# A time mix with its scan as a backbone and the neighbouring batches' other parts in pieces beside it

## The chip, the core and the metric

One core of one Trainium2 chip. The metric is the device time of one execution in microseconds, as the median over runs.

## The reference

The input is a batch of 4 sequences of 512 positions and 512 features in float32. Four layers follow each other: two cross attentions with a feed-forward of 2048, one cross attention with shared keys and values, and an RWKV-like time mix. Only the last one and the norm ahead of it are touched. Its core, for 32 heads of 16 features:

```
xxx = einsum(tanh((xa + sx * maa_x) @ maa_w1), maa_w2)
xm = xa + sx * (maa_stack + xxx)
w = exp(-exp(time_decay + tanh(xw @ td_w1) @ td_w2))
r, k, v, g = xr @ Wr.T, xk @ Wk.T, xv @ Wv.T, silu(xg @ Wg.T)
a = k_t[..., :, None] * v_t[..., None, :]
out = einsum('bhi,bhij->bhj', r_t, u * a + s)
s = a + w_t[..., :, None] * s
```

Here xa is the layer norm of x and sx the difference to the position before. The out of each head is normalised, multiplied by g and Wo and added to x. A feed-forward with its own position difference follows: x + sigmoid(xr2 @ Wfr.T) * (relu(xk2 @ Wfk.T) squared @ Wfv.T).

## The kernel before, in words

The layers run one after the other, each in blocks of its own with its own instruction streams per engine; `out_norm` (L1396) ends the third layer and leaves x in SBUF as `x_res`. `time_mix_block` (L1530) then does one batch at a time (the loops over b are loops of the program), in three stages.

Projections (L1652 to L1698, TensorE; L1765 to L1796, ScalarE; L1839 to L1844, GpSimd; L1895 to L1903, VectorE). Layer norm, transposes to feature-major, the low-rank part `maa1` and its five mixings `mix_in`, each added to by VectorE (L1903) and GpSimd (L1844), then the matrices k, w (two low-rank steps and two exponentials), v, r, g by feature tiles of 128. All matmuls are float32, two instructions each.

Scan (L1702 to L1723). For each feature tile ft (8 heads of 16 features on 128 partitions) the state has 16 rows j per head. For each j TensorE spreads v_j over the head's partitions with a 128x128 matrix of zeros and ones (L1714, L1715: rounded v and the rest), VectorE multiplies by k (L1919) and runs the recurrence along the 512 positions as one scan instruction (L1925), GpSimd multiplies by r (L1857), and TensorE sums over the head into row j of the output (L1723). Four buffers each of a, state and product go round; the spread of step j + 4 waits for the product with k of step j.

Rest (L1727 to L1756). Mean and variance of the heads by a matmul with `heads`, a reciprocal and a root of 128x512 per tile (L1942, L1815), gate, Wo, second layer norm, feed-forward. All eight weight matrices are loaded once. `store_stream` writes x at the end, 4 MB at once.

Of the kernel before, what the change touches and what calls it, by code (L numbers as in the profile page):

```python
# [11 lines left out]
P = 128  # L12
# [1383 lines left out]
def out_norm(nc, name, dram, x_res, spill):  # L1396

    with ExitStack() as ctx:
# [26 lines left out]
        s_xn, s_mul, s_end = sem("x_normalised"), sem("gamma_applied"), sem("x_final")  # L1425
        block = ctx.enter_context(nc.Block())

        @block.sync
        def _(sp):
# [97 lines left out]
VEC3 = ("ln1_w", "ln1_b", "ln2_w", "ln2_b", "maa_x", "maa_k", "maa_w", "maa_v", "maa_r", "maa_g", "decay", "u", "gn_w", "gn_b", "ffn_k", "ffn_r")  # L1527


def time_mix_block(nc, dram, x_res):  # L1530
# [5 lines left out]
    SLOTS = 23  # L1536
    N = 16
    NB = 4
    LAG = 3
    with ExitStack() as ctx:  # L1540
# [6 lines left out]
        bank = [ctx.enter_context(nc.psum_tensor(f"mix_bank{i}", [P, 512], F32)) for i in range(8)]  # L1547
        ident = sb("ident", [P, P])
        spread = sb("spread", [P, N, P], F32R)
        gather = sb("gather", [P, N, P])  # L1550
        heads = sb("heads", [P, P])
        w_maa1 = sb("w_maa1", [P, FT, 5 * 32])
        w_maa2 = sb("w_maa2", [P, 4, D])
        w_maa2g = sb("w_maa2g", [32, D])
        w_td1 = sb("w_td1", [P, FT, 64])
        w_td2 = sb("w_td2", [64, D])
        w_big = sb("w_big", [P, 8, FT, D])
        W = {name: w_big[:, i, :, :] for i, name in enumerate(("k", "v", "r", "g", "o", "fk", "fr", "fv"))}
        vec = sb("vec", [P, dram["vec"].shape[1]])
        column = {name: (lambda i: (lambda ft: vec[:, 4 * i + ft:4 * i + ft + 1]))(i) for i, name in enumerate(VEC3)}  # L1560
        xn = sb("xn", [P, QT, D])
        xa = sb("xa", [P, FT, T + 1])
        mixed = [sb(f"mixed{i}", [P, FT, T]) for i in range(2)]
        spread_raw = mixed[1].rearrange("p a (b m) -> p (a b) m", m=P)

        v_hi = sb("v_hi", [P, T], F32R)
        v_lo = sb("v_lo", [P, T], F32R)
        sx = xn
        lora = sb("lora", [P, T])
        act_t = {name: sb(f"{name}_t", [P, FT, T]) for name in NAMES}  # L1570

        lora_w = act_t["g"][0:64, 0, :]
        lora_g = act_t["g"][0:32, 1, :]
        s0 = sb("s0", [P, FT, N])
        before = sb("before", [P, B, 2, FT])

        a_j = [mixed[1][:, i, :] for i in range(NB)]
        state = [xa[:, i, :] for i in range(NB)]
        y_j = [xn[:, i, :] for i in range(NB)]
        spread_bank = [bank[i][:, :] for i in (6, 7, 0, 1)]  # L1580
        bonus = lora
        stats = sb("stats", [P, QT, 6])
        mv = sb("mv", [P, QT, 2])
        rstd = sb("rstd", [P, QT, 1])
        power = sb("power", [P, QT, 1])
        og = mixed[0]
        kk = act_t["r"]
        gate = act_t["k"]

        LOADS = 9 * 16  # L1590
        s_const = sem("const_loaded")
        s_big = [sem(x) for x in ("w_key_loaded", "w_mix_loaded", "w_rest_loaded")]
        s_spread, s_vhi, s_vlo = sem("spread_ready"), sem("v_high_ready"), sem("v_low_ready")
        s_first = sem("first_loaded")
        s_xn, s_tp, s_xa, s_sx, s_z = (sem(x) for x in ("xn_ready", "turned", "xa_ready", "sx_ready", "z_ready"))
        s_pp, s_pev = sem("projected"), sem("projection_copied")
        s_xx = sem("mix_ready")
        s_mix = sem("mixed_ready")
        s_vb, s_a = sem("v_spread"), sem("a_ready")
# [8 lines left out]
        s_hm = sem("head_mean")  # L1608
        pass_by = {e: sem("pass_" + e) for e in ("pe", "act", "dve", "pool", "sp")}
        block = ctx.enter_context(nc.Block())  # L1610

        @block.sync
        def _(sp):
            def load(signal, *pairs):
# [458 lines left out]
```

## Time and profile before

| | us |
|---|---|
| median of 3 runs (5561.89 to 5585.83) | 5567.97 |
| the profiled execution | 5556.47 |
| its span, first to last instruction | 5554.70 |

The profile is that of one execution. A window gives the busy time of each engine with the number of instructions, then TensorE's granted clock (1 is 2.4 GHz) and the share of the DMA engines; a group of instructions by line gives its count, the time that it covers, the mean of one, and the idle time of its engine before it. PE is TensorE, DVE VectorE, ACT ScalarE, POOL GpSimd, SP SyncE.

### The profile page before, as it was taken

The numbers are of one execution on the slowest core, as the hardware profiler recorded it, in microseconds if no ns is written. First come the engines' busy times: TensorE is split into PE (matmuls) and PEld (weight loads), VectorE is DVE, ScalarE is ACT, GpSimd is POOL, SyncE is SP. The second block draws the span as 40 slices with busy tenths as digits, with TensorE's granted clock in tenths as the row PEclk, the third lists the DMA queues.
The fourth block names the chain that finished last, engine by engine and source line by source line (L and its number), as shares of the span: only waits on it lengthen the run. The fifth ranks groups of instructions, "written<-read, shape, count | busy, mean of one in ns | idle before, by whom it ended". The sixth has DMA issues, their size and how long they took to land. (4 is left out here: it accounts for less than half of the span.)

```text
span 5554.7 us, 77072 instructions
## 1 busy us (share of the span) xinstructions
PE 4667.1 (84%) x27936; PEld 2917.8 (53%) x27936; DVE 3255.4 (59%) x4583; ACT 2308.9 (42%) x3559; POOL 1864.0 (34%) x1671
## 2 busy tenths in 40 slices
PE   8995899879967999699789999998676876867866
PEld 7884444358853443588667777776332332323322
DVE  2112777545436776355278888886558277285284
ACT  2112577722224777232278888886111111101101
POOL 1104577744335776444410000001332142141240
PEclk9997899989987999899899999999898988988898
DMA  5443333123223332222311111111200000000000
GB/s 209 151 150 112 95 107 92 56 94 99 87 77 106 92 104 64 84 91 94 108 53 34 48 29 48 29 30 57 94 0 0 0 0 0 0 0 0 0 0 30
DMA packets 207180, 350.68 MB, mean 63 GB/s; under 512 B 34192, under 2 KB 77584, under 8 KB 204272
## 3 DMA queue, kind: packets, MB, share of 16 engines
q1 hardware_dynamic: 206832, 345.88, 19.6%
q8 instruction: 238, 3.90, 0.3%
q14 instruction: 110, 0.90, 0.1%
HBM read 247.18 MB, written 98.57 MB: 62 GB/s over the span
## 5 line engine op out<-in xcount | busy, mean ns | idle before, releaser
L730 DVE CUSTOM_DVE_ANT_0 at_unused<-at_score,at_mask 128x1024 f32<-128x1024 f32 x512 | 606.9, 1215 | 293.5 <-PE at_score L556 236.4
L711 ACT ACTIVATE at_probs_t<-at_flat,at_key_bias 128x512 f32<-128x512 f32 x1024 | 648.2, 684 | 265.0 <-PE at_flat L574 251.2
L642 POOL TENSOR_TENSOR at_pair<-at_probs_t 128x512 f32<-128x512 f32 x512 | 641.3, 1285 | 159.6 <-ACT at_probs_t L711 148.8
L1037 DVE CUSTOM_DVE_ANT_0 at_probs<-at_score,at_mask 128x1024 f32<-128x1024 f32 x512 | 617.2, 1220 | 106.0 <-PE at_score L888 79.8
L903 PE MATMUL at_half<-at_ident,at_probs 128*128 128x128 f32 x4096 | 564.4, 282 | 58.3 <-issue 44.3
L996 ACT ACTIVATE at_probs<-at_probs,at_low 128x1024 f32<-128x1024 f32 x512 | 594.1, 1161 | 0.2 <-DVE at_low L1037 0.2
L903 PEld LDWEIGHTS at_half<-at_ident,at_probs 128*128 128x128 f32 x4096 | 449.2, 143 | 186.1 <-DVE at_probs_t L1027 95.1
L1723 PE MATMUL mix_bank<-mix_xn,mix_gather 128*128 128x512 f32 x512 | 335.8, 749 | 208.1 <-POOL mix_xn L1857 207.7
L1925 DVE TENSOR_TENSOR_SCAN mix_xa<-mix_w_t,mix_s,mix_mixed 128x512 f32<-128x512 f32 x256 | 463.6, 1816 | 0.0
L574 PE MATMUL at_flat<-at_q_st,at_k_st 128*128 128x512 f32 x1024 | 422.2, 454 | 31.6 <-ACT at_probs_t L711 18.3
L1857 POOL TENSOR_TENSOR mix_xn<-mix_r_t,mix_xa 128x512 f32<-128x512 f32 x256 | 314.4, 1230 | 367.0 <-PE mix_bank L1723 234.9
L992 ACT COPY at_probs_t<-at_half 128x512 f32<-128x512 f32 x608 | 347.8, 589 | 159.3 <-PE at_half L903 152.0
L556 PE MATMUL at_score<-at_k_st,at_q_st 128*128 128x512 f32 x1024 | 313.9, 424 | 72.7 <-ACT at_ident_r L694 45.7
L574 PEld LDWEIGHTS at_flat<-at_q_st,at_k_st 128*128 128x128 f32 x1024 | 173.2, 188 | 379.0 <-ACT at_probs_t L711 226.0
L1027 DVE COPY at_probs_t<-at_half 128x512 f32<-128x512 f32 x416 | 285.8, 687 | 85.8 <-PE at_half L903 84.1
L981 POOL COPY at_v<-at_v_all 128x128 f32<-128x128 f32 x32 | 9.3, 293 | 967.9 <-PE at_head_out L918 967.9
L1295 ACT ACTIVATE ff_hid<-ff_half,ff_vec 128x512 f32<-128x512 f32 x128 | 88.3, 690 | 524.1 <-PE ff_half L40 524.1
L1808 ACT ACTIVATE mix_xa<-mix_s 128x1 f32 x256 | 50.1, 202 | 594.0 <-POOL mix_xn L1857 594.0
L918 PE MATMUL at_head_out<-at_probs_t,at_v 128*32 128x128 f32 x8192 | 277.5, 276 | 0.0
L556 PEld LDWEIGHTS at_score<-at_k_st,at_q_st 128*128 128x128 f32 x1024 | 196.2, 199 | 151.9 <-DMA at_key_u<-in_mask_t 46.5
L1723 PEld LDWEIGHTS mix_bank<-mix_xn,mix_gather 128*128 128x128 f32 x512 | 89.5, 215 | 354.3 <-POOL mix_xn L1857 348.6
L583 PE MATMUL at_head_out<-at_probs_t,at_v 128*32 128x512 f32 x2048 | 272.7, 604 | 0.0
(246 smaller groups left out, 9004.6 us busy)
## 6 DMA issues: line engine op xcount, KB each, us to landing
at_k_st<-spill_k SPq DMA_DIRECT2D x384, 128.0 KB, 2.6
at_q_st<-spill_q SPq DMA_DIRECT2D x576, 64.0 KB, 2.2
ff_w_fc<-in_w_fc SPq DMA_DIRECT2D x128, 256.0 KB, 2.6
ff_w_pr<-in_w_pr SPq DMA_DIRECT2D x128, 256.0 KB, 2.9
spill_k<-kv_k_hi SPq DMA_DIRECT2D x72, 256.0 KB, 2.0
spill_k<-kv_k_lo SPq DMA_DIRECT2D x72, 256.0 KB, 2.3
spill_v<-kv_v_st SPq DMA_DIRECT2D x72, 256.0 KB, 2.0
at_v<-spill_v SPq DMA_DIRECT2D x32, 512.0 KB, 4.4
```

Of the source, the lines that this page charges most:

```text
L556: last = pe.matmul(buffer(n, t)[:, 512 * s:512 * s + 512], q_st[n % 3][:, j, qt * P:qt * P + P], k_st[n % 3][:, j, 512 * s:512 * s + 512], ...
L574: pe.matmul(flat[j % 2][:, :], k_st[n % 3][:, j, kt * P:kt * P + P], q_st[n % 3][:, j, :], start=True, stop=True).then_inc(s_flat, 1)
L642: last = pool.tensor_tensor(pair[(4 * n + kp) % 3][:, j, :], probs_t[2 * kp % 4][:, j, :], probs_t[(2 * kp + 1) % 4][:, j, :], ALU.add)
L711: act.activation(probs_t[k % 4][:, j, :], flat[j % 2][:, :], ACT.Exp, bias=key_bias[:, col:col + 1], scale=-1.0).then_inc(s_exp, 1)
L730: dve.tensor_tensor_reduce(out=unused[t % 2][:, :], in0=buffer(n, t)[:, :], in1=mask[b % 2][:, :], scale=1.0, scalar=3.0e38, op0=ALU.add, ...
L903: last = pe.transpose(half[s][:, c * P:c * P + P], probs[t % RING][:, (4 * s + c) * P:(4 * s + c + 1) * P], ident[:, :])
L992: act.copy(probs_t[t // HPG % 2][:, t % HPG, 4 * s:4 * s + 4, :].rearrange("p a b -> p (a b)"), half[s][:, :]).then_inc(s_pta, 1)
L996: act.activation(probs[t % RING][:, :], probs[t % RING][:, :], ACT.Exp, bias=low[m % 2][:, t:t + 1], scale=-1.0).then_inc(s_exp, 1)
L1037: dve.tensor_tensor_reduce(out=probs[t % RING][:, :], in0=score[:, t % 2, :], in1=mask[b % 2][:, t // HPG, :], scale=1.0, scalar=3.0e38, o ...
L1723: pe.matmul(bank[5][:, :], gather[:, j, :], y_j[j % NB], start=(j == 0), stop=(j == N - 1)).then_inc(s_yu, 1)
L1857: pool.tensor_tensor(y_j[j % NB], act_t["r"][:, bass.ds(ft, 1), :].rearrange("p a t -> p (a t)"), state[j % NB][:, 0:T], ALU.mult).then_in ...
L1925: dve.tensor_tensor_scan(state[i % NB][:, 1:T + 1], per_ft("w"), a_j[i % NB], s0[:, bass.ds(ft, 1), i:i + 1].rearrange("p a j -> p (a j)") ...
```

## The change

`time_mix` takes the place of `time_mix_block` and `store_stream`. `out_norm` stores x to DRAM per batch, and the new block loads it from there, twice per batch (once for the first norm, once to add to), and stores each batch by itself. All batches are written out without program loops.

The scan is the backbone: 64 state rows per batch in 16 quads of four. Beside the backbone of batch b, each engine's queue takes pieces of the projections of batch b + 1 and of the rest of batch b - 1, and TensorE and ScalarE those of the gates g of batch b. `Beside` holds generators that name the slot (0 to 63, one per state row) from which their next piece is due; ScalarE, VectorE and GpSimd take due pieces after each row, TensorE after each quad, at 4q + 3. The order of each queue is fixed when the program is written. All side matmuls use two PSUM banks in turn (`use`): a third result waits until the first has been taken. Banks: four `wide` for the spread, `got` for the output, `extra` for the bonus, two for the side.

Slots of the pieces on TensorE: g 1, 5, 6, 10; mean 0; var 4; back (the inverse deviation to all partitions) 9; o 16, 17, 20, 21; turn c 30; fk 36, 37, 40, 41; fr 42, 44, 45, 46; fv 54, 56, 57, 58; turn a 8; maa1 18; mix 0 to 4 at 22, 24, 43, 53, 60; k 25, 26, 28, 29; td1 32; td2 33; v 48, 49, 50, 52; r 61. Takers: turn a on ScalarE 10, 10, 11, 11; back on VectorE 11, 11, 12, 12; o on VectorE 20, 20, 23, 24; mix on VectorE 24 and 25, 27 and 28, 44 and 45, 54 to 56, 62 and 63; k on ScalarE 27, 28, 30, 30; r on ScalarE 63.

Spread: v and its output are laid out by quarters (Wv, Wg and Wo are permuted on the host), so that the four rows of a quad are spread by four matmuls of 32 rows each, at four row positions of the array; the head sums of four rows go by four matmuls of 32 output columns each, at four column positions. The variance is kept in 32 partitions per tile, so one square root of 128x512 and four reciprocals of 128x128 serve a batch. The position differences move from VectorE to GpSimd, by tiles; scaling by maa_x and ffn_r, the normalising and the feed-forward's square to ScalarE; adding the feed-forward to x to GpSimd. Each weight matrix (1 MB) is loaded anew per batch into two buffers in turn; a load waits until the matrix two before is used up.

The core of the diff:

```diff
                 sp.dma_start(o_f[b % 2][:, :, :], spill["o"][b].rearrange("g p t -> p g t")).then_inc(s_o[b % 2], 16)
+            for b in range(B):
+                sp.wait_ge(s_end, QT * (b + 1))
+                sp.dma_start(spill["x"][b], x_res[:, b, :, :]).then_inc(s_x, 16)
+            sp.wait_ge(s_x, 16 * B)
...
+class Beside:
+
+
+    def __init__(self, *pieces):
+        self.pending = [[next(p, None), p] for p in pieces]
+
+    def take(self, slot):
+        while True:
+            due = [w for w in self.pending if w[0] is not None and w[0] <= slot]
+            if not due:
+                return
+            first = min(due, key=lambda w: w[0])
+            first[0] = next(first[1], None)
+
+
...
-        bank = [ctx.enter_context(nc.psum_tensor(f"mix_bank{i}", [P, 512], F32)) for i in range(8)]
+        wide = [ctx.enter_context(nc.psum_tensor(f"mix_wide{i}", [P, T], F32)) for i in range(4)]
+        got = ctx.enter_context(nc.psum_tensor("mix_got", [P, T], F32))
+        extra = ctx.enter_context(nc.psum_tensor("mix_extra", [P, T], F32))
...
+            weights += ([("g", b)] * (b < B) + [("o", b - 1)] * has_c + [("k", b + 1)] * has_a + [("fk", b - 1), ("fr", b - 1)] * has_c
+                        + [("v", b + 1)] * has_a + [("fv", b - 1)] * has_c + [("r", b + 1)] * has_a)
...
+            def use(what, b, i):
+
+                n = len(taken)
+                who = TAKER.get(what, "act")
+                takes[who] += 1
+                number[what, b, i] = n
+                taken.append((who, takes[who]))
+                if n >= 2:
+                    pe.wait_ge(s_took[taken[n - 2][0]], taken[n - 2][1])
+                return bank[n % 2]
+
...
+            def spread_quad(b, q):
+
+                m, n = FT * b + q // 4, QUADS * b + q
+                if q % 4 == 0:
+                    pe.wait_ge(s_vhi, m + 1)
+                    pe.wait_ge(s_vlo, m + 1)
+                for jj in range(4):
+                    if n:
+                        pe.wait_ge(s_a, 4 * (n - 1) + jj + 1)
+                    row = slice(32 * jj, 32 * jj + 32)
+                    pe.matmul(wide[jj][:, :], spread[row, q % 4, :], v_hi[row, :], start=True, stop=False, tile_position=(32 * jj, 0))
+                for jj in range(4):
+                    row = slice(32 * jj, 32 * jj + 32)
+                    pe.matmul(wide[jj][:, :], spread[row, q % 4, :], v_lo[row, :], start=False, stop=True, tile_position=(32 * jj, 0)).then_inc(s_sp, 1)
+
+            def gather_quad(b, q):
+
+                m, n = FT * b + q // 4, QUADS * b + q
+                pe.wait_ge(s_y, 4 * n + 4)
+                if q % 4 == 0 and m:
+                    pe.wait_ge(s_og, m)
+                for jj in range(4):
+                    last = pe.matmul(got[32 * jj:32 * jj + 32, :], gather[:, q % 4, :], y_j[jj][:, :], start=(q % 4 == 0), stop=(q % 4 == 3),
+                                     tile_position=(0, 32 * jj), skip_group_check=True)
+                last.then_inc(s_g, 1)
+
+            def bonus_heads(m):
+                pe.wait_ge(s_ruk, m + 1)
+                if m:
+                    pe.wait_ge(s_bm, m)
+                pe.matmul(extra[:, :], heads[:, :], ruk[:, :], start=True, stop=True).then_inc(s_bh, 1)
...
+            Beside(projections(0)).take(END)
+            for b in range(B):
+                side = Beside(gates(b), *([rest(b - 1)] if b else []), *([projections(b + 1)] if b + 1 < B else []))
+                spread_quad(b, 0)
+                for q in range(QUADS):
+                    if q:
+                        gather_quad(b, q - 1)
+                    if q + 1 < QUADS:
+                        spread_quad(b, q + 1)
+                    if q % 4 == 2:
+                        bonus_heads(FT * b + q // 4)
+                    side.take(4 * q + 3)
+                gather_quad(b, QUADS - 1)
+                side.take(END)
+            Beside(rest(B - 1)).take(END)
...
+            def weight():
+                n = len(started)
+                started.append(n)
+                if n >= 2:
+                    sp.wait_ge(s_summed, summed(*weights[n - 2], FT - 1))
+                sp.dma_start(w_big[n % 2][:, :, :], dram["big"][:, W_ROW[weights[n][0]]]).then_inc(s_w[n % 2], 16)
...
+            def high(m):
+                if m:
+                    act.wait_ge(s_sp, 16 * m)
+                act.wait_ge(*took("v", m // FT, m % FT))
+                act.copy(v_hi[:, :], act_t[m // FT % 2]["v"][:, m % FT, :]).then_inc(s_vhi, 1)
+
+            def first_state(n, jj):
+
+                b, ft, j = n // QUADS, n % QUADS // 4, 4 * (n % 4) + jj
+                if n:
+                    act.wait_ge(s_y, 4 * (n - 1) + jj + 1)
+                act.activation(state[jj][:, 0:1], s0[:, b, ft, j:j + 1], ACT.Copy).then_inc(s_s0, 1)
+
...
+                for q in range(QUADS):
+                    m, n, ft = FT * b + q // 4, QUADS * b + q, q // 4
+                    if q % 4 == 1:
+                        pool.wait_ge(s_ru, m + 1)
+                        pool.tensor_tensor(ruk[:, :], ruk[:, :], k[:, ft, :], ALU.mult).then_inc(s_ruk, 1)
+                    if n:
+                        pool.wait_ge(s_g, n)
+                    for jj in range(4):
+                        pool.wait_ge(s_st, 4 * n + jj + 1)
+                        pool.wait_ge(s_s0, 4 * n + jj + 1)
+                        pool.tensor_tensor(y_j[jj][:, :], r[:, ft, :], state[jj][:, 0:T], ALU.mult).then_inc(s_y, 1)
+                        side.take(4 * q + jj)
+                    if q % 4 == 2 and ft + 1 < FT:
+                        low(m + 1)
...
+            for b in range(B):
+                side = Beside(*([rest(b - 1)] if b else []), *([projections(b + 1)] if b + 1 < B else []))
+                t = act_t[b % 2]
+                dve.wait_ge(*took("r", b, FT - 1))
+                for q in range(QUADS):
+                    m, n, ft = FT * b + q // 4, QUADS * b + q, q // 4
+                    for jj in range(4):
+                        dve.wait_ge(s_sp, 4 * n + jj + 1)
+                        if n:
+                            dve.wait_ge(s_st, 4 * (n - 1) + jj + 1)
+                        dve.tensor_tensor(a_j[jj][:, :], wide[jj][:, :], t["k"][:, ft, :], ALU.mult).then_inc(s_a, 1)
+                    if q % 4 == 0 and q:
+                        finish(m - 1)
+                    if q % 4 == 3:
+                        bonus(m)
+                    for jj in range(4):
+                        j = 4 * (q % 4) + jj
+                        if q == 0 and jj == 0:
+                            dve.wait_ge(s_dec, FT * (b + 1))
+                        dve.wait_ge(s_a, 4 * n + jj + 1)
+                        if n:
+                            dve.wait_ge(s_y, 4 * (n - 1) + jj + 1)
+                        dve.tensor_tensor_scan(state[jj][:, 1:T + 1], t["w"][:, ft, :], a_j[jj][:, :], s0[:, b, ft, j:j + 1], ALU.mult, ALU.add).then_inc(s_st, 1)
+                        side.take(4 * q + jj)
+                finish(FT * b + FT - 1)
+                side.take(END)
...
+    time_mix(nc, mix, spill, out)
```

## Rows read from the trace of the kernel before

**Rows 1.** The page: busy time, share of the span and instructions of each engine.
```profile
PE 4667.1 (84%) x27936; PEld 2917.8 (53%) x27936; DVE 3255.4 (59%) x4583; ACT 2308.9 (42%) x3559; POOL 1864.0 (34%) x1671
```

**Rows 2.** Windows by stage: length, each engine's busy us, clock, DMA share, GB/s.
```profile
4354.00:4471.00 117.00, 98.54 (x216) 40.32 (x216) 24.93 (x38) 20.99 (x34) 23.93 (x21) 0.89 0.00 0
...
4471.00:4650.00 179.00, 121.49 (x264) 50.24 (x264) 156.40 (x140) 14.51 (x68) 83.92 (x68) 0.89 0.00 0
...
4650.00:4750.00 100.00, 71.42 (x160) 32.38 (x160) 47.18 (x59) 19.88 (x28) 1.02 (x1) 0.84 0.00 0
...
4354.00:4750.00 396.00, 291.45 (x640) 122.93 (x640) 228.52 (x236) 55.38 (x129) 108.87 (x90) 0.87 0.00 0
```

**Rows 3.** Groups by line, time mix: count | busy us, mean ns | idle before.
```profile
L1925 DVE TENSOR_TENSOR_SCAN mix_xa<-mix_w_t,mix_s,mix_mixed 128x512 f32<-128x512 f32 x256 | 463.6, 1816 | 0.0
...
L1755 PE MATMUL mix_bank<-mix_w_big,mix_r_t 128*128 128x512 f32 x128 | 55.6, 592 | 0.0
...
L1844 POOL TENSOR_TENSOR mix_mixed<-mix_mixed,mix_xa 128x512 f32<-128x512 f32 x80 | 91.7, 1176 | 296.7 <-DVE mix_mixed L1903 296.7
...
L1942 DVE RECIPROCAL mix_xn<-mix_xn 128x512 f32<-128x512 f32 x16 | 53.6, 3353 | 0.5
...
L1642 PE MATMUL mix_bank<-mix_ident,mix_xn 128*128 128x128 f32 x128 | 27.9, 409 | 101.0 <-DVE mix_xn L1883 57.6 <-ACT mix_spread L1763 43.4
```

**Rows 4.** Timeline of VectorE and GpSimd in one scan: start, length, instruction.
```profile
4080.11 1.28 DVE L1925 TENSOR_TENSOR_SCAN mix_xa<-mix_w_t,mix_s,mix_mixed 128x512 f32<-128x512 f32 x1
...
4096.07 0.66 DVE L1919 TENSOR_TENSOR mix_mixed<-mix_bank,mix_k_t 128x512 f32<-128x512 f32 x1
4096.65 1.83 DVE L1925 TENSOR_TENSOR_SCAN mix_xa<-mix_w_t,mix_s,mix_mixed 128x512 f32<-128x512 f32 x1
...
4096.31 1.09 POOL L1857 TENSOR_TENSOR mix_xn<-mix_r_t,mix_xa 128x512 f32<-128x512 f32 x1 [1.25 <-PE mix_bank L1723]
...
4113.75 3.00 DVE L1925 TENSOR_TENSOR_SCAN mix_xa<-mix_w_t,mix_s,mix_mixed 128x512 f32<-128x512 f32 x2
...
4115.75 3.12 POOL L1857 TENSOR_TENSOR mix_xn<-mix_r_t,mix_xa 128x512 f32<-128x512 f32 x2 [1.25 <-PE mix_bank L1723]
```

**Rows 5.** TensorE in array parts: groups by line, then timeline at a switch.
```profile
L583 PE MATMUL at_head_out<-at_probs_t,at_v 128*32 128x512 f32 x2048 | 272.7, 604 | 0.0
...
L888 PE MATMUL at_score<-at_k_st,at_q_st 64*128 64x512 f32 x136 | 25.3, 450 | 0.1
...
2900.45 0.71 PE L903 MATMUL at_half<-at_ident,at_probs 128*128 128x128 f32 x5
...
2901.09 0.64 PE L918 MATMUL at_head_out<-at_probs_t,at_v 128*32 128x128 f32 x16
```

**Rows 6.** Timeline at both ends of the time mix; transfers, us to landing.
```profile
3945.85 2.49 DVE L1516 TENSOR_TENSOR x_res<-x_res,on_row 128x512 f32<-128x512 f32 x4
...
4057.51 16.51 PE L1674 MATMUL mix_bank<-mix_mixed,mix_w_big 128*128 128x512 f32 x32 [2.75 <-POOL mix_mixed L1844]
...
4077.40 0.79 PE L1714 MATMUL mix_bank<-mix_v_hi,mix_spread 128*128 128x512 f32 x1 [3.38 <-POOL mix_v_lo L1851]
...
5433.91 3.01 DVE L1925 TENSOR_TENSOR_SCAN mix_xa<-mix_w_t,mix_s,mix_mixed 128x512 f32<-128x512 f32 x2
...
5493.81 16.87 PE L1745 MATMUL mix_bank<-mix_mixed,mix_w_big 128*128 128x512 f32 x32 [6.07 <-DVE mix_mixed L1961]
5510.51 13.90 PE L1750 MATMUL mix_bank<-mix_w_big,mix_mixed 128*128 128x512 f32 x32
...
5538.78 2.48 DVE L1973 TENSOR_TENSOR x_res<-x_res,mix_xn 128x512 f32 x4
...
mix_w_big<-in_m_big SPq DMA_DIRECT2D x1, 1024.0 KB, 9.5
...
out<-x_res SPq DMA_DIRECT2D x1, 4096.0 KB, 12.6
```

More of the change, by code:

```diff
@@ L1566, in time_mix_block @@
+        act_t = [{name: sb(f"{name}_t{i}", [P, FT, T]) for name in NAMES} for i in range(2)]
         v_hi = sb("v_hi", [P, T], F32R)
         v_lo = sb("v_lo", [P, T], F32R)
[L1568 to L1577, printed above, removed]
@@ new lines, in time_mix, with summed, took @@
+        LN = {which: n for n, which in enumerate(norms)}
+        W_AT = {which: n for n, which in enumerate(weights)}
+        W_ROW = {name: i for i, name in enumerate(("k", "v", "r", "g", "o", "fk", "fr", "fv"))}
+        TAKER = {"mean": "dve", "back": "dve", "o": "dve", "fv": "dve", "maa2": "dve"}
+        number, taken, takes = {}, [], {"act": 0, "dve": 0}
+        def summed(what, b, i):
+            return number[what, b, i] + 1
+        def took(what, b, i):
+            who, count = taken[number[what, b, i]]
+            return s_took[who], count
@@ new lines, in of @@
+        def of(what, b, i):
+            return bank[number[what, b, i] % 2]
+        consts = ((ident[:, :], "ident"), (vec[:, :], "vec"), (before[:, :, :, :, :], "before"), (spread_raw, "spread"), (w_maa1[:, :, :], "maa1"), (w_maa2[:, :], "maa2"),
+                  (w_two[:, :], "two"), (w_td1[:, :, :], "td1"), (gather[:, :, :], "gather"), (heads[:, :], "heads"), (heads_out[:, :], "heads_out"),
+                  (heads_in[:, :], "heads_in"), (heads_back[:, :], "heads_back"), (s0[:, :, :, :], "s0"))
@@ new lines, in _ @@
+            pool.wait_ge(s_spread, 1)
+            Beside(projections(0)).take(END)
+            for b in range(B):
+                side = Beside(*([rest(b - 1)] if b else []), *([projections(b + 1)] if b + 1 < B else []))
+                r, k = act_t[b % 2]["r"], act_t[b % 2]["k"]
+                low(FT * b)
+                pool.wait_ge(*took("r", b, FT - 1))
+                for q in range(QUADS):
[12 more added lines that the diff above has]
+                        low(m + 1)
+                side.take(END)
@@ L1977, in store_stream, with take @@
-def store_stream(nc, out, x_res):
-    with nc.semaphore("x_stored") as s_x, nc.Block() as block:
-        @block.sync
-        def _(sp):
-            sp.dma_start(out.rearrange("b (q p) d -> p b q d", p=P), x_res[:, :, :, :]).then_inc(s_x, 16)
-            sp.wait_ge(s_x, 16)
+            def take(what, b, i):
+                dve.wait_ge(s_summed, summed(what, b, i))
+                assert taken[number[what, b, i]][1] == taking[0] + 1, (what, b, i)
+                taking[0] += 1
+                return of(what, b, i)[:, :]
@@ new lines, in bonus, with finish @@
+            def bonus(m):
+                dve.wait_ge(s_bh, m + 1)
+                dve.tensor_tensor(ruk[:, :], extra[:, :], act_t[m // FT % 2]["v"][:, m % FT, :], ALU.mult).then_inc(s_bm, 1)
+            def finish(m):
+                dve.wait_ge(s_bm, m + 1)
+                dve.wait_ge(s_g, 4 * (m + 1))
+                dve.tensor_tensor(act_t[m // FT % 2]["v"][:, m % FT, :], got[:, :], ruk[:, :], ALU.add).then_inc(s_og, 1)
+            dve.wait_ge(s_const, CONSTS * 16)
+            Beside(projections(0)).take(END)
@@ L1985, in network @@
+            Beside(rest(B - 1)).take(END)
 def network(nc, x, out, dram, mix):
@@ L2041 @@
     l = "L3_xattn_"
[L2042 to L2048 removed]
+    quarter = np.arange(P).reshape(8, 4, 4).transpose(2, 1, 0).reshape(-1)
+    by_j = (np.arange(FT)[:, None] * P + quarter[None, :]).reshape(-1)
```

827 lines of the change are left out of this document (450 added, 377 removed).

## The prediction

> **What bounds the kernel now.** I read the page first, for the share of each engine [rows 1]: no engine is full on average, so the bound has to be looked for stage by stage. The windows by stage show that [rows 2]. A batch of the time mix takes 396 us in three stages that follow each other: projections 117, scan 179, output and feed-forward 100. Projections and the last stage are TensorE's (98.5 us busy of 117, 71.4 of 100) with VectorE mostly idle (24.9 and 47.2). In the scan VectorE is busy 156.4 of 179 and TensorE 121.5. Side by side, the batch needs 291 us of TensorE, 229 of VectorE and 109 of GpSimd: one after the other they add up, beside each other they would not.
>
> What limits the scan is seen in the groups by line and the timeline of one step [rows 3, 4]. A scan takes 1.28 us where GpSimd is quiet, and 1.83 in the steady state. There GpSimd's product starts at 4096.31 and ends at 4097.40; the scan that was issued at 4096.65 ends at 4098.48, that is 1.08 after GpSimd's end. At the end of a tile it is the other way round: GpSimd starts at 4115.75, inside the second of two scans, which end at 4116.75, and its two products end at 4118.87, 2 x 1.06 later. So a scan and a GpSimd product of this size do not run together: they take turns, 1.08 for one and about 1.09 for the other. The product with the spread PSUM bank (0.58 from start to start) does run beside GpSimd. A step of one state row therefore lasts 0.24 + 1.09 + 1.08, about 2.4 us, 64 of them a batch.
>
> **The change, part by part.** The sum is made against the profiled execution: 5554.70 us of span, 5556.47 in all. It lies 11.5 us (0.2%) under the median of the three runs. About 0.5%, 28 us, is what a measurement can tell from no change.
>
> Unit prices [rows 3]: one feature tile (four fp32 matmuls, eight instructions) 8 x 55.6/128 = 3.5 us of TensorE, one fp32 matmul 0.87, four transposes 4 x 27.9/128 = 0.87; a GpSimd product or sum 1.09 to 1.18, I take 1.12; a scan 1.08; a spread product 0.58.
>
> Not shown before are matmuls in quarters of the array by rows. The nearest rows [rows 5]: in quarters by columns 2048 instructions have 272.7 us of union at 604 ns each, 0.133 apiece, against 0.43 for whole ones; halves by rows take 25.3/136 = 0.19. So four quarter gathers cost 8 x 0.133 = 1.07 us where four whole ones cost 3.5. Eight spread instructions cost between 8 x 0.133/2 = 0.5 (they hold one pass, not two) and 8 x 0.43 = 3.5; I take 0.7, near the tiled rows. Going from whole to quarter mode, the next instruction came at 2901.09 where the run of five begun at 2900.45 would have gone on at 2901.0: 0.1 us. Three switches a quad make 0.3. A quad (four state rows) is then 2.1 us of TensorE.
>
> By rows the mode switches add 192 x 0.1 = 19 us of TensorE, already in these 2.1. The Trainium skill, TensorEngine Tiling (Array Packing), Key Properties, says that changing the tiling mode drains TensorE. If that drain were a full matmul of 604 ns at each of 192 switches, it would be 116 us; the row shows a sixth of that.
>
> Totals of a middle batch, backbone and both sides:
> TensorE: 35 feature tiles (k, v, r, g, o and three of the feed-forward four each, three for the low-rank parts) 122, 36 single matmuls 31, eight groups of transposes 7, the column-tiled variance 1, 16 quads 34: 195 us.
> The turn-taking of scan and GpSimd: 64 scans 69, 64 products + 4 low parts + 4 of the bonus + 28 of the projections + 16 of the rest = 116 x 1.12 = 130, two small powers 2, four VectorE sums of two SBUF tensors 3: 204 us. Side work thus lands on the scan's bottleneck: 52 more GpSimd operations a batch, some moved there from VectorE (the differences), each blocks a scan or is blocked by one.
> VectorE alone: 64 x (0.58 + 1.08) = 106, and some 56 side operations of about 0.7 (0.66 in [rows 4]) with the reciprocals' 3.4 and small ones, 45: 151. ScalarE: 55 before [rows 2], plus about 25 for the normalising and squaring moved onto it. Neither binds. The reciprocals fall from four of 3.35 to the worth of one a batch.
> The first batch has no rest beside it (turn-taking 182), the last no projections (172).
>
> Sums are not reached, as queues are in order and all side work shares two PSUM banks. TensorE may take a third result only after its taker, sitting behind its own slot, has freed the bank. I walked the 16 quads of a middle batch by the slot numbers, the period of a quad being the latest of TensorE's side pieces + 2.1, the GpSimd queue, and the bank holds: quad 1: 11; 2: 19 (turns, then the inverse deviation, wait for slots 10 to 12); 3: 11; 4: 15 (maa1 waits for slot 20); 5: 13; 6: 18 (k waits for slot 28); 7: 12; 8 and 9: 11 each; 10: 15.5 (mix 2 waits for slot 44); 11 to 14: 13 each; 15 and the next batch's 0: 38, because the last r tiles (14 us of TensorE), the rounding of v and its low part lie between the last scan and the next first one. That is 227. The first batch by the same walk is 174 up to its quad 15, plus 38; the last 162. Backbone: 174 + 38 + 2 x 227 + 162 = 828.
>
> The start [rows 6]: the stage before ended at 3948.3; its last store and the new load of x (1 MB each; a load of that size landed in 9.5 us) and 14 small loads put the first statistics, by estimate, at about 3962 to 3966; before they followed within 3 us. Transposes on two banks and differences on GpSimd (4 x 1.1, then 4 sums) lengthen the way to the low-rank matmul by some 5, eaten into by the constants that it waited for before: it comes 15 late. The third mixing, now behind the low-rank exponentials, adds 6; the g tiles (16.5, and 2.75 of waiting before them) move out. First spread 4077.4 + 15 + 6 - 19.3 = 4079.
>
> The end: from the last scan's end (5436.9) to the last sum 104 us before. The shorter reciprocal gives 10, adding o tile by tile 2; the longer way of differences and normalising takes back about 7, and the store is 1 MB instead of 4 (between 12.6/4 = 3 and 9.5; I take 5, for 12.6). 104 - 10 - 2 + 7 + 5 = 104, store included, against 117.8 (5554.70 - 5436.92).
>
> DMA: 32 weight loads of 1 MB instead of one set. Each is issued when the matrix two before is used up and has 15 us or more until its use, against 9.5 to land; on SP nothing queued behind them is needed sooner. Without that cover each would cost up to 9.5. I cost them at nothing.
>
> Sum: 4079 + 828 + 104 = 5011, and 64 x 0.3 = 19 for semaphore hand-offs (0.24 seen between 4096.07, where VectorE goes on, and GpSimd's start [rows 4]): 5030, with the 1.8 around the span about **5032 us**, 9.4% under.
>
> **The rivals.**
> (a) The engines slip past the holds and only the turn-taking sum counts: 182 + 204 + 204 + 172 = 762, total 4079 + 762 + 104 = 4945. For it: takers are placed some slots behind makers. Against: nothing is double-buffered over a quad. Chance 0.15.
> (b) Head-of-line blocking costs more. Each of the eight holds in a middle batch also stops what is queued behind it on ScalarE, VectorE and GpSimd; with half a quad, 6 us, each, and five holds in the outer batches: (8 + 8 + 5 + 5) x 6 = 156, total 5188. For it: a waiting take sits before GpSimd's next product in the same queue. Chance 0.24.
> (c) Quarters by rows do not overlap, or every switch holds TensorE for a whole matmul of 604 ns: 2.7 us or 1.5 us a quad more, about 48 quads bound by TensorE, 130 or 72: total 5160 or 5105. Against: halves do overlap [rows 5]. Chance 0.07.
> (d) Slower than before. TensorE waits for slots so often that its clock stays at the lower level. At that level an instruction of 512 columns takes twice 0.43: the same 32 took 16.87 after a wait of 6 us and 13.90 in a dense stretch [rows 6]. With sums of 127, 195, 195 and 118 doubled the backbone is 1270, the edges 115 more: 4079 + 1270 + 104 + 115 = 5568, and the holds on top 5600. It decides only if the granted clock is near 0.5 throughout; it is 0.84 to 0.89 in all stages now, with idle stretches as long [rows 2]. Chance 0.03.
>
> **How the numbers follow.** Forecast 0.51, (a) 0.15, (b) 0.24, (c) 0.07, (d) 0.03. The likeliest is 5032. The range takes in (a) and (b) with the 20 us of the hand-off term around each, 4925 to 5205; (d) and half of what (a) and (b) leave open beyond their values make up the 0.2 outside. Only (d) and a remainder of blocking far worse than (b) are not faster: faster 0.95, within 0.5% 0.02, slower 0.03.
>
> **What the next profile would show.** Right: scans that start at about 4080 and end near 4910; four gathers within about 1.1 us; GpSimd and scans that still take turns; TensorE's clock near 0.9; quads of 11 to 19 us and a gap of about 25 us in the scans at each batch's end, with r in it; the store of 1 MB after the last sum. Wrong: middle batches of over 260 us, quads spread out by takes that wait for slots, spread matmuls one behind another, or a scan of 1.28 us with GpSimd running through it.

## The result and the profile after

The changed kernel takes 5238.44 us (median, 5233.52 to 5244.55) against 5567.33 (5561.89 to 5585.83): a ratio of 0.9404, 95% interval 0.938 to 0.9428. The forecast was 5032, the range ended at 5205. The profiled execution took 5236.78 us, 205 over the forecast.

The page of the changed kernel, engines' busy time, then three groups (count | busy us, mean ns | idle before and what ended it). They answer to [rows 1, 3].

```profile
PE 4460.4 (85%) x27968; PEld 2789.1 (53%) x27968; DVE 3078.0 (59%) x4439; ACT 2359.4 (45%) x3645; POOL 2117.0 (40%) x1783
...
L2103 POOL TENSOR_TENSOR mix_y<-mix_r_t,mix_state 128x512 f32<-128x512 f32 x256 | 409.7, 1615 | 345.1 <-PE mix_got L1825 215.5
...
L2230 DVE TENSOR_TENSOR_SCAN mix_state<-mix_w_t,mix_s,mix_a 128x512 f32<-128x512 f32 x256 | 403.1, 1618 | 4.6 <-POOL mix_y L2103 4.6
...
L1695 PE MATMUL mix_bank<-mix_mixed,mix_w_big 128*128 128x512 f32 x640 | 333.6, 681 | 52.2 <-POOL mix_mixed L2058 19.0
```

Read first what ended GpSimd's idle time: 215.5 of 345.1 us, the gather matmul. The scan hardly waits (4.6), and not for the gather; yet something else on VectorE must, or the batches would be short. They are not. Windows from first scan to first scan of the four batches, and the tail (length; PE, PEld, DVE, ACT, POOL busy; clock; DMA share; GB/s), beside [rows 2]:

```profile
4101.00:4339.40 238.40, 172.61 (x481) 59.85 (x480) 163.98 (x167) 43.45 (x114) 150.07 (x101) 0.71 0.06 22
4339.40:4630.50 291.10, 231.28 (x649) 87.25 (x648) 178.16 (x201) 67.41 (x151) 167.79 (x118) 0.80 0.11 39
4630.50:4917.30 286.80, 228.56 (x649) 85.41 (x648) 180.04 (x201) 67.27 (x151) 169.40 (x118) 0.82 0.10 37
4917.30:5121.10 203.80, 134.26 (x446) 50.21 (x445) 168.88 (x166) 43.62 (x109) 139.07 (x85) 0.79 0.06 22
5121.10:5235.00 113.90, 78.66 (x176) 32.99 (x176) 24.23 (x36) 25.08 (x36) 26.13 (x21) 0.80 0.15 56
```

A middle batch fell from 396 us to 287 to 291, where 227 were forecast. No engine is full in it: TensorE is busy 231 of 291, VectorE 178. VectorE carries the backbone, so its idle time, 113 us, is what to explain. VectorE's waits in that batch (waited for; us in total, times, longest):

```profile
DVE mix_v_t L2204 <- PE mix_got L1825: 43.9, 4, 15.9
DVE mix_mixed L2156 <- PE mix_bank L1711: 18.5, 4, 9.6
DVE mix_a L2218 <- PE mix_wide L1816: 13.5, 3, 7.7
DVE mix_xc L2179 <- PE mix_bank L1703: 11.6, 3, 7.2
DVE mix_shift L2137 <- POOL mix_rstd L2035: 8.7, 2, 6.6
```

Nearly all of it (101 us with the smaller rows) is waiting for TensorE, the largest part for the gather (L1825), by the finish of a group's outputs (L2204), which stands ahead of the scans in VectorE's queue. One such place in the timeline, first GpSimd, then TensorE, then VectorE (start, length; in brackets the idle time before and who ended it):

```profile
4392.45 1.29 POOL L2103 TENSOR_TENSOR mix_y<-mix_r_t,mix_state 128x512 f32<-128x512 f32 x1 [10.62 <-PE mix_got L1825]
...
4401.68 1.26 POOL L2103 TENSOR_TENSOR mix_y<-mix_r_t,mix_state 128x512 f32<-128x512 f32 x1
4402.90 2.50 POOL L2065 TENSOR_TENSOR mix_g_t<-mix_k_t,mix_g_t 128x512 f32<-128x512 f32 x2
...
4403.00 1.94 PE L1825 MATMUL mix_got<-mix_y,mix_gather 128*32 128x512 f32 x8 [9.99 <-POOL mix_y L2103]
4404.86 0.80 PE L1813 MATMUL mix_wide<-mix_v_hi,mix_spread 32*128 32x512 f32 x4
...
4413.52 2.93 PE L1703 MATMUL mix_bank<-mix_w_big,mix_g_t 128*128 128x512 f32 x3 [7.43 <-POOL mix_g_t L2065]
...
4405.07 0.69 DVE L2204 TENSOR_TENSOR mix_v_t<-mix_got,mix_ruk 128x512 f32<-128x512 f32 x1 [9.55 <-PE mix_got L1825]
```

One stop runs through three queues. GpSimd waits 10.6 us for the gather of the quad before, because the one set of y buffers has not been read yet: TensorE comes to that gather only at 4391.27. Its four products, with five side operations in between, are done at 4402.9; so TensorE, at its next gather, has nothing to do for 10 us; VectorE, with its scans queued behind the finish, waits 9.55 for that gather. Then TensorE waits 7.4 for gate products that come behind GpSimd's next product. After these 10 us TensorE's granted clock is 0.50, the lower level, and the gather at 4403 takes 1.94 us; at the full clock (1.00, at 4354.8) it takes 1.06.

At the ends [rows 6]: the stage before ended at 3961.1 in this execution (3948.3 before), the first spread began at 4097.29 (forecast 4079), the last scan ended at 5121.1, the end is 113.9 later (forecast 104). The 205 us are thus 13 of the stages ahead, whose work the change leaves alone (in the profiles of the runs below they end between 3950 and 3972), 5 at the start, 177 in the backbone (1023.8 from first spread to last scan for 847) and 10 in the tail.

### The profile page after: what moved, and what is told of

Same layout as the page of the kernel before. It is cut to its first block and busy times, and to the rows that moved or that the text cites. A ratio compares the mean times of both kernels' runs of the same rounds, so it can differ in the third digit from the quotient of the medians.

```text
span 5235.0 us, 74778 instructions
## 1 busy us (share of the span) xinstructions
PE 4460.4 (85%) x27968; PEld 2789.1 (53%) x27968; DVE 3078.0 (59%) x4439; ACT 2359.4 (45%) x3645; POOL 2117.0 (40%) x1783
## 5 line engine op out<-in xcount | busy, mean ns | idle before, releaser
L2103 POOL TENSOR_TENSOR mix_y<-mix_r_t,mix_state 128x512 f32<-128x512 f32 x256 | 409.7, 1615 | 345.1 <-PE mix_got L1825 215.5
L2230 DVE TENSOR_TENSOR_SCAN mix_state<-mix_w_t,mix_s,mix_a 128x512 f32<-128x512 f32 x256 | 403.1, 1618 | 4.6 <-POOL mix_y L2103 4.6
L1695 PE MATMUL mix_bank<-mix_mixed,mix_w_big 128*128 128x512 f32 x640 | 333.6, 681 | 52.2 <-POOL mix_mixed L2058 19.0
L2004 ACT ACTIVATE mix_state<-mix_s 128x1 f32<-128x1 f32 x256 | 50.8, 201 | 529.9 <-POOL mix_y L2103 529.8
L1695 PEld LDWEIGHTS mix_bank<-mix_mixed,mix_w_big 128*128 128x128 f32 x640 | 137.6, 221 | 250.9 <-issue 218.8
```

Source lines behind the costliest of these rows:

```text
L1695: last = pe.matmul(dst[:, :], w[:, ft, o * P:o * P + P], x[:, ft, :], start=(ft == 0), stop=(ft == FT - 1))
L2103: pool.tensor_tensor(y_j[jj][:, :], r[:, ft, :], state[jj][:, 0:T], ALU.mult).then_inc(s_y, 1)
L2230: dve.tensor_tensor_scan(state[jj][:, 1:T + 1], t["w"][:, ft, :], a_j[jj][:, :], s0[:, b, ft, j:j + 1], ALU.mult, ALU.add).then_inc(s_st, 1)
```

## The experiments

**Theories.** H: the queues hold each other, through the gather and through takes that stand ahead of scans and products. U: TensorE's side work comes in lumps longer than a quad; slack of one quad doesn't even them out. C: TensorE works at the lower clock level and stretches its work (231 us for the 195 of the forecast). P: scans and GpSimd's products take turns, and there are too many of the latter. U was put only after runs 1 to 4.

**1. Two sets of y buffers.** GpSimd waits for the gather one quad later; some small tensors are shared to make room.
```
+ y_j = [... for i in range(8)]        # was 4; index 4 * (n % 2) + jj
- if n: pool.wait_ge(s_g, n)
+ if n >= 2: pool.wait_ge(s_g, n - 1)
```


> GpSimd's products go into eight buffers in two sets, so a quad's products no longer wait for the head sum of the quad before (small norm tensors are shared to make room). Theory H (the queues hold each other: GpSimd's next product waits for TensorE's head sum, which stands behind side pieces held for their takers): GpSimd's waits for the head sum, 147 us in the two middle batches, fall by half or more, total 70 to 150 us under the changed kernel, about 5090 to 5165. Theory C (TensorE's lower clock level stretches its work, 231 us busy a middle batch instead of 195): its work stays, 0 to 20 us less. Theory P (scan and GpSimd take turns, and GpSimd has too much side work): no change.

5205.31 us (5197.86 to 5206.17; ratio 0.9342, 0.9327 to 0.9358), 33 less, middle batches 280. Less than H foresaw: GpSimd's waits for the gather went (147.1 to 8.0 us in the two middle batches), but it waited longer for scans instead (26.5 to 76.0), and VectorE's finish still waited 77.7.

**2. Parts not beside.** All `side.take` in the loops go, so that the pieces run behind the scans.
```
- side.take(4 * q + jj)      # on all four engines; side.take(END) stays
```


> All pieces are taken at the end of a batch's scan and none beside it; the pieces of the projections and of the rest still alternate with each other. All theories: backbone quads of 9.0 us as the shortest ones now, 4 x 16 x 9 = 576 plus about 20; the side work of a batch alone 115 to 190 us; in all about 5430, so that the quads alone are worth some 125 us of the 320 won, and what runs beside the scan some 200. Under H the excess over the walk disappears from the scan itself: no quad over 10 us.

5499.38 us, 69 over the 5430 expected. The quads alone take 158 us a batch, 9.9 a quad for the 9.0 expected:

```profile
4393.60:4551.70 158.10, 53.01 (x246) 12.58 (x245) 151.95 (x132) 16.55 (x69) 125.12 (x70) 0.54 0.00 0
```

VectorE is busy 152 of them: the turn-taking of [rows 4], with hardly a wait. All of the change but the pieces beside the scans gives 68 us of 5567, the pieces beside them the other 261.

**3 and 4. Spread through whole rows; gather through whole columns.** One part of the change undone in each.
```
- pe.matmul(wide[jj], spread[row, q % 4, :], v_hi[row, :], ..., tile_position=(32 * jj, 0))
+ pe.matmul(wide[jj], spread[:, 4 * (q % 4) + jj, :], v_hi[:, :], ...)
```


> The spread goes through whole 128x128 matrices again, eight matmuls a quad one after the other, 1.9 us at full clock or 3.4 at the lower level where the quarters take about 0.9 now. H and C: TensorE's queue is on the path in most quads, 60 to 130 us more than the changed kernel. P: hidden behind the scans, within 20 us.

```
- pe.matmul(got[32 * jj:32 * jj + 32, :], gather[:, q % 4, :], y_j[jj], ..., tile_position=(0, 32 * jj))
+ pe.matmul(got[:, :], gather[:, j, :], y_j[jj], start=(j == 0), stop=(j == N - 1))
```


> The head sums go through whole 128x128 matrices again: 3.5 us a quad for 1.06. GpSimd's next product waits for the whole of it, so H gives 64 x 2.4 = 155 us more than the changed kernel; C somewhat less, as a busier TensorE keeps its clock, 100 to 150; P 0 to 60, as scans fill the wait.

Whole rows: 5247.71 us, 9 more. Whole columns: 5365.89 (0.9636, 0.962 to 0.9652), 127 more. Groups of a middle batch, the gather of the run with whole columns, then that of the changed kernel:

```profile
L1826 PE MATMUL mix_got<-mix_y,mix_gather 128*128 128x512 f32 x128 | 66.8, 670 | 13.4 <-POOL mix_y L2103 13.4
```
```profile
L1825 PE MATMUL mix_got<-mix_y,mix_gather 128*32 128x512 f32 x128 | 22.2, 718 | 12.4 <-POOL mix_y L2103 12.4
```

Mean times of one instruction are alike; four run together. A gather lengthened by 44.6 us a batch makes the batch 32 to 38 longer; a spread lengthened by 20.7 (42.0 for 21.3) only 3 to 7. TensorE's other work got shorter at a higher clock in both runs (0.84 to 0.85 for 0.80 to 0.82); in all it is busy 34 to 39 us more with the long gather and 11 to 15 more with the long spread. So a microsecond of TensorE is not worth the same everywhere: the spread runs a quad ahead, the gather is in the ring of waits seen above. That speaks against a mere sum of work. It doesn't decide for H: for the spread H and C both asked for 60 to 130 us and missed, and 127 for the gather lies in C's range and under H's 155.

**5. Late finish.** Experiment 1, and VectorE's finish behind the four scans of the quad (ScalarE's and GpSimd's parts of the next bonus move a step later with it).
```
-                    if q % 4 == 0 and q:
-                        finish(m - 1)
                     dve.tensor_tensor_scan(...)
+                    if q % 4 == 0 and q:      # behind the loop over jj
+                        finish(m - 1)
```


> The two sets of y buffers of the run before it (5205.31 us), and besides VectorE's finish of a group's outputs, which waited for a gather 77.7 us in the two middle batches there, stands behind the four scans of the quad instead of ahead of them. H (the engines' queues hold each other through the gather): 20 to 50 us less than with two sets alone, some 5155 to 5185 us. U (TensorE's side work comes in lumps longer than a quad, and the light quads between them leave it idle): the scans run ahead by one quad at most in any case, within 12 us of two sets alone. C (TensorE's lower clock level) and P (turns of VectorE and GpSimd): within 10 us.

5157.75 us (0.9258, 0.9241 to 0.9275), as H had it. **The same with one set of y buffers:**

> VectorE's finish behind the scans, with one set of y buffers as in the changed kernel: GpSimd waits for the gather of the quad before it, VectorE for it only one quad later. If the two waits for the gather stand in a chain (H as first put: the y buffers), VectorE runs into GpSimd's wait instead, and within 10 us of 5238.44 is left. If VectorE's finish is the hold that counts, 35 to 55 us less, 5183 to 5203 us. If each holds by itself, 15 to 35 us less.

5208.21 us (0.935, 0.9334 to 0.9367). The second set alone gives 33 us, the late finish alone 30, both 81: two waits for one matmul, and while either stands it catches part of what the other lets go. Each holds by itself, as the third case had it.

**6. GpSimd's sums left out.**
```
- pool.tensor_tensor(mixed[f % 2][:, ft, :], ..., ALU.add).then_inc(s_mix, 1)
+ pool.sem_inc(s_mix, 1)
```


> Leaves out the 20 sums on GpSimd in each batch that add the input to the five mixed inputs (1.25 us each beside the scan, 25 us a batch); only their semaphore steps stay. P (too much GpSimd work beside scans that take turns with it): 20 to 25 us less a batch in the three batches that have them beside the scan, 60 to 75 us less, some 5165 to 5180 us. U and C: GpSimd is idle for over a third of a middle batch, so 5 to 25 us less in all, from mixed inputs that are there earlier. H: 20 to 40 us less.

5199.37 us, 39 less, the upper end of H; 7 to 11 a middle batch for 25 us of GpSimd's work, where P asked for 20 to 25. P is no main cause.

**7. Fillers for the clock.**
```
+ if b and q in (3, 4, 12):   # wait for the bonus, then 5, 3, 3 matmuls into the bonus's bank, idle then
```


> The changed kernel with eleven matmuls a batch into an unused bank, in the steps in which TensorE has little to do (3, 4 and 12 of 16), so that it comes to the full steps at its full clock; their result is not used. C: the quads behind them (5 and 13) start at the upper level, 3 to 6 us less a batch, 10 to 20 us less in all, 5218 to 5228 us. H and U: the added matmuls lie in idle time of TensorE, and where they reach into the step behind they cost; within 8 us, or up to 15 us more.

5235.22 us, the same. Two quads in the changed kernel, then the same two with fillers:

```profile
4405.70:4414.70 9.00, 1.57 (x6) 0.67 (x3) 9.00 (x9) 0.20 (x1) 7.61 (x5) 0.50 0.00 0
4414.70:4438.60 23.90, 23.90 (x65) 9.24 (x64) 12.24 (x15) 3.22 (x10) 9.54 (x7) 0.94 0.00 0
```
```profile
4407.10:4416.10 9.00, 5.08 (x13) 2.00 (x10) 9.00 (x9) 0.20 (x1) 7.60 (x5) 0.88 0.00 0
4416.10:4439.70 23.60, 23.60 (x64) 9.11 (x63) 12.33 (x16) 3.22 (x10) 9.56 (x8) 0.93 0.00 0
```

The clock of the light quad rose from 0.50 to 0.88; the full quad behind it had 0.94 anyway and stayed as long. In these quads the low clock sits where TensorE has time, and C falls for them. For the other quads it is not tested by this run. The rows also show U: 1.6 us of TensorE in one quad, 23.9 of 23.9 in the next.

**8. Slots alone,** on the changed kernel, and then on the late finish (called moved slots below).
```
- gate products, GpSimd: slots 15, 15, 16, 16        + 13, 13, 14, 14
- last sums of mix 2 and 3, GpSimd: 48; 58           + 47; 57
- shifts, VectorE: 27; turn c, TensorE: 30           + 28; 31 (normed c 29, 29, 29, 30)
```


> Moves slots alone: GpSimd's gate products from slots 15 and 16 to 13 and 14, the last sums of the second and third mixed input one slot earlier, VectorE's shifts and what follows them one slot later, so that three waits go that the trace of the changed kernel shows in a middle batch: 7.5 us (the output product for the gate), 11.5 us at the first mix (shifts behind GpSimd's power), 6 us (values for a sum). H: each gives back what it held, 15 to 20 us a middle batch and some 5 to 10 in the outer ones, 40 to 55 us less, some 5185 to 5200 us. U: the quads behind them are TensorE's, so half of that at most, 5 to 25 us less. C and P: nothing, within 10 us.

5208.23 us, 30 less: between the theories.

> The run with two sets of y buffers and the late finish (5157.75 us) with the moved slots (alone they gave back 30 us of 5238.44) on top. H: the two are different holds, so most of the 30 us comes on top, 15 to 30 us less, 5128 to 5143 us, and the quad in which the output product waits for the gate (27 us, behind a quad of 13 in which TensorE does 3 us of work) loses 5 us and more in each middle batch. U: with TensorE at work for 227 us of a batch of 267, what one quad loses the next has more; within 10 us of 5157.75.

5144.41 us (0.9233, 0.9214 to 0.9252), 13 less than the late finish, just under what H asked and over U's 10: part of the three holds had gone with the gather's (the waits for the shifts had fallen from 17.4 to 8.3 us in the two middle batches, those of the output product for the gate from 14.9 to 9.8). No version that does all the work is clearly faster; it is 94 us under the changed kernel, and middle batches take 263.

One hold stayed and grew. The gate products, now earlier, fall into a quad in which GpSimd has other sums as well, and TensorE waits 14.5 us for its products there, 10 in the changed kernel. The quad, and the gather at its end:

```profile
4371.20:4388.80 17.60, 5.54 (x22) 2.03 (x23) 11.35 (x11) 2.42 (x8) 17.60 (x12) 0.61 0.00 0
...
4383.27 1.93 PE L1824 MATMUL mix_got<-mix_y,mix_gather 128*32 128x512 f32 x8 [14.47 <-POOL mix_y L2102]
```

GpSimd is busy for all of its 17.6 us (12.9 with the late finish alone), and the quad behind it fell from 27.2 to 20.6: of the 6.6 us won there 4.7 were lost ahead of it, which is nearer to U.

**9. Three quarters of TensorE's sums left out,** on the changed kernel and on the moved slots.
```
- for ft in range(FT):            # in feature_major and time_major
+ for ft in range(FT - 1, FT):
```


> Leaves out three of the four feature tiles that each output of the nine products sums (k, v, r, g, o, fk, fr, fv and their like), so a quarter of those matmuls is left; 84 us of TensorE's work less in a middle batch (231 to 147), about half of that in the first and the last, some 31 us less ahead of the first scan and 42 behind the last. U and C (TensorE's work sets the length of the quads it fills): 80 to 110 us less a middle batch, 190 to 216 us each, 30 to 50 in each outer batch, with the ends 300 us less and more. H with takers as the cause: 30 to 50 us less a middle batch. P: 0 to 20 us less a middle batch.

> The first of these runs, with three of four feature tiles of the nine products left out of their sums. In the changed kernel the same cut took 193 us off, 28 of them ahead of the first scan and 38 behind the last, and only 45 and 38 us off a middle batch though 84 us of TensorE's work at the full clock went. H: what was left there were the holds, which are gone here, so a middle batch falls by more than in the changed kernel, by 50 to 70 us to 190 to 210 us, and the time to 4880 to 4930 us. U: as in the changed kernel, by 35 to 45 us. C (work at the lower clock level fills the batch): by less than 35 us.

The cut takes 192 of a middle batch's 649 instructions, so it is eight products and not nine; at 0.43 us each [rows 3] that is, by estimate, the 84 us.

5044.97 us, 193 less, of it 41 a middle batch; and 4989.58, 155 less than with all sums, 34 a middle batch. So U as first put (80 to 110) is wrong for the changed kernel: of 84 us of work some 41 were on the path. And H as put here (50 to 70) is wrong too; its premise, that the holds are gone, isn't met either, as the one of 14.5 us stays. The 35 and 32 us of the two middle batches lie at and under the lower end of U's 35 to 45, the 32 in C's "less than 35", so this run doesn't part U from C. First the middle batch of the moved slots, then the same with a quarter of the sums:

```profile
4315.40:4578.40 263.00, 219.67 (x649) 83.03 (x648) 186.57 (x202) 65.86 (x151) 178.92 (x118) 0.86 0.12 44
```
```profile
4282.50:4510.30 227.80, 160.47 (x457) 50.63 (x456) 190.03 (x202) 66.40 (x151) 182.40 (x118) 0.71 0.14 47
```

With a quarter of the sums another limit comes up: in two quads of that batch GpSimd is busy throughout (17.8 of 17.8 and 16.3 of 16.3 us). So the 34 us need not be all that TensorE's work costs.

**10. Later takes.** Do the remaining 36 us belong to slots, or to TensorE? On the moved slots, VectorE's takes alone move, with GpSimd's sums behind them.
```
- o: 20, 20, 23, 24   mix 2: 44, 44, 45, 45   mix 3: 54, 55, 55, 56
+ o: 20, 21, 24, 24   mix 2: 45, 45, 46, 46   mix 3: 55, 55, 56, 56     # first run
+ o: 21, 21, 24, 24   mix 2: 46, 46, 47, 47   mix 3: 56, 56, 56, 56     # second
```


> On the version with two sets of y buffers, late finish and moved slots (5144.41 us), VectorE takes the first output sum and the second, third and fourth mixing product one slot later, so that one more scan (1.3 to 2.4 us) runs ahead of each wait for TensorE; in a middle batch there these waits are 6.2, 8.7 and 7.6 us of VectorE's 76 idle ones. If VectorE's waits between scans are what is left over the forecast (H), each gives back a scan, 4 to 7 us a middle batch, 8 to 16 us less in all, 5128 to 5136 us. If TensorE is merely full (U), VectorE waits as long elsewhere, and the time stays within 5 us.

> The same with the third and fourth mixing product two slots later than in the version with moved slots, and GpSimd's sums of them all in one slot behind. H: up to two scans for each wait, 8 to 14 us a middle batch, 16 to 30 us less than 5144.41. U: within 5 us. If the two shared PSUM banks decide (TensorE then waits for VectorE's later take, with the next gather and spread behind it): no better than one slot later, or up to 20 us more.

What moved is what the diff has: the second and third output sum (the first too in the second run), and the third and fourth mixing product.

5144.29 us (0.9233, 0.922 to 0.9245) and 5147.19 (0.924, 0.9228 to 0.9253): no gain. Quads 5, 6, 13 and 14 of a middle batch with the moved slots, then in the first of these runs:

```profile
4388.80:4409.40 20.60, 20.60 (x61) 7.91 (x60) 12.25 (x15) 2.48 (x8) 8.33 (x6) 1.00 0.00 1
4409.40:4426.20 16.80, 13.91 (x34) 3.63 (x32) 14.93 (x24) 1.23 (x4) 12.01 (x10) 0.73 0.18 62
4512.80:4531.00 18.20, 17.43 (x50) 6.42 (x49) 10.61 (x13) 2.99 (x10) 9.65 (x7) 0.97 0.16 59
4531.00:4547.70 16.70, 16.70 (x52) 6.66 (x54) 11.14 (x14) 0.81 (x4) 13.72 (x9) 0.93 0.00 0
```
```profile
4387.50:4403.10 15.60, 15.60 (x49) 5.86 (x48) 10.04 (x14) 2.49 (x8) 7.44 (x6) 1.00 0.01 2
4403.10:4421.80 18.70, 17.40 (x45) 5.44 (x43) 16.38 (x26) 1.23 (x4) 10.44 (x9) 0.84 0.15 56
4508.60:4526.90 18.30, 17.86 (x51) 6.44 (x49) 10.52 (x11) 3.55 (x11) 8.89 (x5) 0.95 0.16 58
4526.90:4547.30 20.40, 18.32 (x54) 7.52 (x58) 11.30 (x15) 0.81 (x4) 13.85 (x10) 0.88 0.00 0
```

Quad 5 lost 5.0 us, quads 6 and 14 took back 1.9 and 3.7: TensorE has the same pieces in the same order to do, and is at work for 15.6 of 15.6, 17.4 of 18.7, 17.9 of 18.3 and 18.3 of 20.4 us, at a clock of 0.84 to 1.00. In these quads that is U. The shared banks of the last expectation are met by "no better" too, but TensorE's waits until VectorE had taken a mixing product didn't grow (6.6 us in that batch, then 8.9 and 5.4), so they don't explain it. Nor does the clock in the quads that TensorE fills: with the moved slots it is 1.00, 0.98, 1.00 and 0.93 in quads 5, 11, 12 and 14, and a full one would give back under 2 us of them, by estimate (0.02 x 19.8 + 0.07 x 16.7). In the quads that TensorE fills only in part, order and clock were not separated.

## Why the prediction was wrong

**Direction and kind were right.** Faster; the batch overlapped; quarter gathers in 1.06 us at the full clock (forecast 1.07); turn-taking (a GpSimd product takes 2.10 us beside a scan and 1.26 alone), 32 weight loads that cost nothing (4.5 us each, and from the first spread on no engine's wait ends with one), and a long hand-off at each batch's end, though longer than forecast (43 to 47 us between the gathers of the two quads, forecast 38).

On that turn-taking the Trainium skill, GPSIMD Engine Reference, Key points, says that GpSimd shares its SBUF interfaces with VectorE and contends with VectorE instructions that have two SBUF inputs. The scan, which reads two, agrees: 1.62 us on average here, 1.25 at the least.

**The step that failed is the walk through the quads,** 227 us (232 with its share of the hand-off term) for a middle batch that took 287 to 291; the whole backbone 847 for 1024. The prediction's own signs of being wrong came: middle batches of over 260 us, and quads spread out by takes. It let the period of a quad be the latest of TensorE's side pieces, GpSimd's queue and the banks, each taken as on time at its start, and had no line for the gather as something that others wait for. The starts of the gathers show where: intervals 2, 4, 6, 8 and 12 took 25.5, 24.9, 27.4, 19.5 and 19.6 us, forecast 19, 15, 18, 11 and 13. Two things stand in the place of the step, nearly alike in size, the first shown by runs and the second only in part:
- Holds in the queues. Without the two waits for the gather and the three moved slots the backbone, first scan to last, falls from 1020 us (4101.0 to 5121.1) to 932 (4097.5 to 5029.4).
- What is left, 932 for 847, is 36 us in a middle batch (263 for 227). Between the starts of the gathers there, intervals 5, 10 and 13 took 53.5 us, forecast 41.5, with TensorE at work for 48.7 of them at a clock of 0.89 to 0.96: the walk gave these lumps of its work too little. Interval 3 took 16.2, forecast 11, because of GpSimd's full quad. Intervals 2 and 6 took 48.6, forecast 37, and the hand-off 46.1, forecast 38, with TensorE busy for 37.3 and 37.9 at a clock of 0.66 to 0.86; whether their order or the clock makes them long stays open, as no run put the pieces in another order. With a quarter of the sums the backbone falls to 836 (4081.6 to 4918.1), below the 847: the walk's 227 was met (228 and 231) only without 84 us of TensorE's work.

**The TensorE term was too small.** 195 us of work were 231 busy, as a feature tile took 4.1 us instead of 3.5 (130.8 us for 32) and gather and spread together 2.7 instead of 2.1 (43.5 us for 16 quads). The fillers show for light quads alone that such a stretch costs nothing.

**The rivals.** (b), 5188, came nearest, and its mechanism is half of the cause. Its nearness is in part luck: it counted holds of a slot at 156 us, and the two waits for the gather, which recur every quad and every fourth quad, were not among them; these and three slots gave back 94 of the 205 us over the forecast. (a) fell: the engines don't slip past; 4945 was reached by no run that does all the work. (c) fell: quarters overlap, as four by rows take 0.80 us at 4404.86 where one whole spread took 0.79 before [rows 6]. The switch is cheap: the spread at 4404.86 in row quarters starts within the 1.94 us of the gather in column quarters begun at 4403.00. The Trainium skill, TensorEngine Tiling (Array Packing), Key Properties, has the change of mode drain TensorE; no gap of a whole matmul's 0.6 us is seen there. (d) fell: the batches' clock is 0.71 to 0.82. That is lower than the 0.9 that the prediction named as a sign, but not 0.5 throughout.

**Small misses.** The start 5 us, and the tail 10: the output products began only 29.6 us after the last scan, at 5150.7. The range ended 33 us too low, as it added some 20 us to (b) and let no case hold both its holds and a fuller TensorE.

## What to carry to other kernels

Where one engine's long chain carries side work in queues, count for every result who waits for it and what stands behind the waiter: a matmul costs by its place in the ring of waits too, and not by its length alone (44.6 us more of gather a batch cost 127 us in all, 20.7 more of spread 9). Price a step by all the pieces that it must issue one after the other; a total that fits into the batch doesn't help where only one step of slack lies between steps. Two waits for one result are best taken away together, as each hides part of what the other costs (33 and 30 us alone, 81 together). And a piece moved out of one engine's way can fill another's quad: look, after a move, at which engine is now busy throughout.

## What the runs showed of the hardware

With three quarters of the sums gone the granted clock of a middle batch fell from 0.80 to 0.68, and TensorE's busy time by 70 us (231.28 to 161.25) instead of the 84 that the sums take at the full clock by estimate (192 instructions at 0.43 us): less work was done at a lower clock. That no time follows from a higher one is shown for the light quads alone.
